# Spline node work unrolled over blocks of 128 rows, with one of three cube products on GpSimd and the norms in the same block

## The edit

The loops over the 20 blocks are unrolled. TensorE transposes straight from `agg` (four PSUM buffers, three blocks ahead) and waits for the scaled weights only after the first three transposes. GpSimd no longer copies rows: it clears a block of `agg` once that is transposed, and multiplies the squared `far` by `far`. ScalarE writes the distances of the next block ahead of the squares of this one. VectorE keeps the `near` cube and the subtraction, and takes the layer norm's variance per block. Behind the loop, in the same block, normalising, squared norms (14 on ScalarE, 6 on VectorE) and table stores run without a barrier between them; the call of `layernorm` and the stage `norms` go.

```diff
+    DVE_NORMS = tuple(range(2, W, 3))
+    ACT_NORMS = tuple(w for w in range(W) if w not in DVE_NORMS)
...
-        turn = [ctx.enter_context(nc.psum_tensor(f"n1_turn{b}", [P, D], FP32)) for b in range(2)]
+        turn = [ctx.enter_context(nc.psum_tensor(f"n1_turn{b}", [P, 512], FP32)) for b in range(4)]
...
             @block.gpsimd
             def _(pool):
-                for i in rounds(pool, W // 2):
-                    for b in range(2):
-                        w = i * 2 + b
-                        wait(pool, turned, w - 1)
-                        nc.gpsimd.tensor_copy(row[:, b, :], at(k.agg, w, D)).then_inc(brought, 1)
+                def cube_far(w):
+                    pool.wait_ge(far_sq, w + 1)
+                    nc.gpsimd.tensor_tensor(sq[:, w % 2, :, :], sq[:, w % 2, :, :], far[:, w % 2, :, :], ALU.mult).then_inc(far_cubed, 1)
+
+                for w in range(W):
+                    pool.wait_ge(turned, w + 1)
+                    nc.gpsimd.memset(k.agg[:, w, :], 0.0)
+                    cube_far(w)
...
+                def distances(w):
+                    act.wait_ge(turned, w + 1)
+                    wait(act, near_cubed, w - 1)
+                    for n in range(NB):
+                        last = F(near[:, w % 2, n, :], turn[w % 4][:, 0:D], ACT.Abs, bias=centre[:, n:n + 1], scale=2.0)
+                    last.then_inc(dist_in, 1)
+
+                def squares(w):
+                    act.wait_ge(far_in, w + 1)
+                    wait(act, basis_in, w - 1)
+                    F(sq[:, w % 2, :, :], far[:, w % 2, :, :], ACT.Square).then_inc(far_sq, 1)
+                    act.wait_ge(near_in, w + 1)
+                    F(sqn[:, w % 2, :, :], near[:, w % 2, :, :], ACT.Square).then_inc(near_sq, 1)
...
+                distances(0)
+                for w in range(W):
+                    if w + 1 < W:
+                        distances(w + 1)
+                    squares(w)
+                    silu(w)
+                act.wait_ge(var_in, W)
+                F(rstd[:, :], mv[:, :, 1], ACT.Sqrt, bias=eps[:, 0:1]).then_inc(root_in, 1)
+                for n, w in enumerate(ACT_NORMS):
+                    act.wait_ge(normed, w + 1)
+                    wait(act, squared, n - 1)
+                    F(junk[:, n % 2, :], k.xs[:, w, 0:D], ACT.Square, accum_out=k.xs[:, w, D:AW]).then_inc(squared, 1)
...
+                def clip(w):
+
+                    dve.wait_ge(dist_in, w + 1)
+                    wait(dve, far_cubed, w - 1)
+                    V.tensor_scalar(far[:, w % 2, :, :], near[:, w % 2, :, :], 2.0, 2.0, ALU.min, ALU.subtract).then_inc(far_in, 1)
+                    dve.wait_ge(far_in, w + 1)
+                    V.tensor_scalar(near[:, w % 2, :, :], near[:, w % 2, :, :], 1.0, 1.0, ALU.min, ALU.subtract).then_inc(near_in, 1)
+
+                def cube_near(w):
+                    dve.wait_ge(near_sq, w + 1)
+                    V.scalar_tensor_tensor(sqn[:, w % 2, :, :], sqn[:, w % 2, :, :], 4.0, near[:, w % 2, :, :], ALU.mult, ALU.mult).then_inc(near_cubed, 1)
+
+                def combine(w):
+                    dve.wait_ge(far_cubed, w + 1)
+                    dve.wait_ge(near_cubed, w + 1)
+                    wait(dve, multiplied, w - 1)
+                    V.tensor_tensor(basis[:, w % 2, :, :], sqn[:, w % 2, :, :], sq[:, w % 2, :, :], ALU.subtract).then_inc(basis_in, 1)
...
-                    nc.vector.tensor_tensor(sq[:, b, :, :], sq[:, b, :, :], far[:, b, :, :], ALU.mult).then_inc(cube_in, 1)
...
+                clip(0)
+                for w in range(W + 2):
+                    if w + 1 < W:
+                        clip(w + 1)
+                    if 1 <= w <= W:
+                        combine(w - 1)
+                    if 2 <= w:
+                        take(w - 2)
+                    if w < W:
+                        cube_near(w)
+                dve.wait_ge(root_in, 1)
+                link(V.reciprocal(rstd[:, :], rstd[:, :]))
+                for w in range(W):
+                    V.tensor_scalar(k.xs[:, w, 0:D], k.xs[:, w, 0:D], mv[:, w, 0:1], rstd[:, w:w + 1], ALU.subtract, ALU.mult).then_inc(normed, 1)
+                    if w in DVE_NORMS:
+                        n = DVE_NORMS.index(w)
+                        dve.wait_ge(normed, w + 1)
+                        wait(dve, summed, n - 1)
+                        V.tensor_tensor_reduce(out=junk2[:, n % 2, :], in0=k.xs[:, w, 0:D], in1=k.xs[:, w, 0:D], scale=1.0, scalar=0.0,
+                                               op0=ALU.mult, op1=ALU.add, accum_out=k.xs[:, w, D:AW]).then_inc(summed, 1)
-                link(nc.vector.memset(k.agg[:, :, :], 0.0))
...
             @block.tensor
             def _(pe):
-                pe.wait_ge(scaled, 1)
...
+                for w in range(3):
+                    turn_rows(w)
+                pe.wait_ge(scaled, 1)
+                for w in range(W):
+                    if w + 3 < W:
+                        turn_rows(w + 3)
+                    multiply(w)
+
+            @block.sync
+            def _(sp):
+                for w in range(W):
+                    if w in DVE_NORMS:
+                        sp.wait_ge(summed, DVE_NORMS.index(w) + 1)
+                    else:
+                        sp.wait_ge(squared, ACT_NORMS.index(w) + 1)
+                    sp.dma_start(k.x2_table[w * P:(w + 1) * P, :], k.xs[:, w, :]).then_inc(stored, 16)
+                sp.wait_ge(stored, 16 * W)
-    layernorm(nc, k, sem, "n1", None, None, 0, None)
...
-def norms(nc, k, sem):
...
-        phase(norms, sem)
```

More of the change, by code:

```diff
@@ L788, in tmp @@
             return ctx.enter_context(nc.sbuf_tensor(name, shape, dt))
+        eps = tmp("n1_eps", [P, 1])
+        junk2 = tmp("n1_junk2", [P, 2, D])
         centre = tmp("n1_centre", [P, NB])
-        row = tmp("n1_row", [P, 2, D])
-        aggT = tmp("n1_aggT", [P, 2, D])
+        mv = tmp("n1_mv", [P, W, 2])
+        rstd = tmp("n1_rstd", [P, W])
         siluT = tmp("n1_siluT", [P, 2, D])
+        junk = tmp("n1_junk", [P, 2, D])
         near = tmp("n1_near", [P, 2, NB, D])
@@ L797, in nodes_spline @@
         basis = tmp("n1_basis", [P, 2, NB, D])
-        turn = [ctx.enter_context(nc.psum_tensor(f"n1_turn{b}", [P, D], FP32)) for b in range(2)]
+        turn = [ctx.enter_context(nc.psum_tensor(f"n1_turn{b}", [P, 512], FP32)) for b in range(4)]
         prod = [ctx.enter_context(nc.psum_tensor(f"n1_prod{b}", [P, 512], FP32)) for b in range(2)]
[L800 to L803, removed]
+        (turned, silu_in, dist_in, near_in, far_in, far_sq, near_sq, near_cubed, far_cubed, basis_in, multiplied, xs_in, stats_in, var_in, root_in,
+         normed, squared, summed, stored, centred, ch, scaled) = (sem("n1_" + n) for n in (
+             "turned", "silu_in", "dist_in", "near_in", "far_in", "far_sq", "near_sq", "near_cubed", "far_cubed", "basis_in",
+             "multiplied", "xs_in", "stats_in", "var_in", "root_in", "normed", "squared", "summed", "stored", "centred", "ch", "scaled"))
         with nc.Block() as block:
@@ L813, in _ @@
+                for w in range(W):
+                    pool.wait_ge(turned, w + 1)
+                    nc.gpsimd.memset(k.agg[:, w, :], 0.0)
+                    cube_far(w)
             @block.scalar
             def _(act):
-                act.wait_ge(centred, 1)
[L816 to L828, removed]
+                F = nc.scalar.activation
@@ new lines, in silu @@
+                def silu(w):
+                    wait(act, multiplied, w - 1)
+                    F(siluT[:, w % 2, :], turn[w % 4][:, 0:D], ACT.Silu).then_inc(silu_in, 1)
+                act.wait_ge(centred, 1)
+                distances(0)
[6 more added lines that the diff above has]
+                F(rstd[:, :], mv[:, :, 1], ACT.Sqrt, bias=eps[:, 0:1]).then_inc(root_in, 1)
@@ L832, in _ @@
                 link = Chain(dve, ch)
-                link(nc.vector.tensor_scalar(centre[:, :], k.iota[:, 0:NB], -1.0, 3.0, ALU.mult, ALU.add))
-                nc.vector.tensor_copy(centre[:, :], centre[:, :]).then_inc(centred, 1)
+                V = nc.vector
+                link(V.memset(eps[:, :], LN_EPS))
+                link(V.tensor_scalar(centre[:, :], k.iota[:, 0:NB], -1.0, 3.0, ALU.mult, ALU.add))
+                V.tensor_copy(centre[:, :], centre[:, :]).then_inc(centred, 1)
                 for n in range(NB):
-                    last = nc.vector.scalar_tensor_tensor(k.wsp[:, n, :, :], k.wsp[:, n, :, :], 1.0 / 6.0, k.scaler[:, :, :], ALU.mult, ALU.mult)
+                    last = V.scalar_tensor_tensor(k.wsp[:, n, :, :], k.wsp[:, n, :, :], 1.0 / 6.0, k.scaler[:, :, :], ALU.mult, ALU.mult)
@@ L837, in _ @@
                 last.then_inc(scaled, 1)
-                def take(w, b):
+                def clip(w):
[4 more added lines that the diff above has]
+                    V.tensor_scalar(near[:, w % 2, :, :], near[:, w % 2, :, :], 1.0, 1.0, ALU.min, ALU.subtract).then_inc(near_in, 1)
@@ L840, in take @@
```

(32 more changed lines are left out.)

## The program it belongs to

```python
base = jax.nn.silu(agg) @ base_weight.T
sp = _b_splines(agg, grid)                       # 7 cubic basis functions of each of 256 features
scaled_w = spline_weight * spline_scaler[..., None]
spline_out = jnp.einsum('nik,oik->no', sp, scaled_w)
...
x = _layernorm(x + base + spline_out)            # eps 1e-5; next layer gathers rows of x and their squared norms
```

## Where the time went without the edit

| | |
|---|---|
| median of 3 runs | 4653.06 us |
| the profiled execution, its own time | 4671.89 us |
| span in the trace of that execution | 4670.0 us |
| granted TensorE clock, mean over the span | 0.942 of full speed |
| PE busy, share of the span | 3873.0 us (83%) |
| DVE busy | 3071.7 us (66%) |
| POOL busy | 2610.2 us (56%) |
| ACT busy | 1876.0 us (40%) |
| VectorE's add to `xs` (line 841) and statistics (line 843), mean of one | 0.42 us and 0.43 us |
| GpSimd's copy of rows (line 811) in the loop, mean of one | 1.02 us |

### Its profile

One profiled execution on the slowest core, in us unless ns is written; L12 is line 12 of the kernel. 1 busy time (PEld: TensorE's weight loads), 2 busy tenths in 40 slices (PEclk: granted clock), 3 DMA queues, 4 the chain that ended last, 5 costly groups with the idle time before them and its releaser, 6 DMA issues. The chain is left out here.

```text
span 4670.0 us, 103159 instructions
## 1 busy us (share of the span) xinstructions
PE 3873.0 (83%) x19982; PEld 3234.5 (69%) x19983; DVE 3071.7 (66%) x10349; ACT 1876.0 (40%) x5994; POOL 2610.2 (56%) x2771
## 2 busy tenths in 40 slices
PE   5999999759999999684777776752899999999993
PEld 4777777647777777573555555541699999999993
DVE  4444444436655555785777777775588888888887
ACT  0000000010000000464888888874355555555552
POOL 5777777517777777203666666620344455444441
PEclk7999999989999999886999999986999999999996
DMA  6888888517777777102333333310456665656652
GB/s 207 235 235 236 236 234 236 145 51 232 230 231 229 228 229 230 42 0 73 96 96 97 96 95 98 94 44 9 144 171 173 170 172 171 171 171 171 172 171 66
DMA packets 457136, 722.46 MB, mean 155 GB/s; under 512 B 76310, under 2 KB 347550, under 8 KB 456998
## 3 DMA queue, kind: packets, MB, share of 16 engines
q0 software_dynamic: 149696, 437.90, 34.5%
q1 hardware_dynamic: 259493, 239.79, 16.6%
q10 hardware_dynamic: 47808, 43.54, 2.7%
HBM read 664.35 MB, written 56.57 MB: 154 GB/s over the span
## 5 line engine op out<-in xcount | busy, mean ns | idle before, releaser
L357 POOL DMA_INDIRECT l_rows<-p_table,l_idx x664 | 630.1, 949 | 649.8 <-ACT l_idx L348 545.6
L348 ACT ACTIVATE l_idx<-src_t 128x2 int32 (+1 forms) x1339 | 263.8, 198 | 1531.7 <-DVE l_msg L744 779.7
L357 POOL DMA_INDIRECT l_rows<-x_table,l_idx x672 | 635.3, 945 | 379.5 <-ACT l_idx L348 202.6
L357 POOL DMA_INDIRECT l_rows<-h_table,l_idx x664 | 650.3, 979 | 212.4 <-issue 186.2
L357 POOL DMA_INDIRECT l_rows<-in_x,l_idx x664 | 629.5, 948 | 219.1 <-issue 192.2
L372 DVE TENSOR_TENSOR agg<-agg,l_seg 128x257 f32 (+1 forms) x1332 | 555.6, 417 | 205.6 <-issue 142.3
L1226 PE MATMUL l_seg<-l_scaled,l_hot 128*128 128x257 f32 x1344 | 412.0, 433 | 263.1 <-ACT l_scaled L1048 197.9
L1657 PE MATMUL l_p_core<-w,l_hidT 128*128 128x256 f32 x2656 | 627.1, 379 | 0.0
L1657 PEld LDWEIGHTS l_p_core<-w,l_hidT 128*128 128x128 f32 x2656 | 503.6, 190 | 67.2
L364 DVE TENSOR_SCALAR l_hot<-iota,rel_t 128x128 f32<-128x128 f32 (+1 forms) x1992 | 502.5, 303 | 6.1 <-PEq L1763 0.9
L1226 PEld LDWEIGHTS l_seg<-l_scaled,l_hot 128*128 128x128 f32 x1344 | 250.6, 207 | 347.5 <-ACT l_scaled L1048 313.3
(11 more groups left out here) (312 smaller groups left out, 8270.9 us busy)
## 6 DMA issues: line engine op xcount, KB each, us to landing
l_attr<-in_ea SPq DMA_DIRECT2D x664, 192.0 KB
l_attr<-in_ea SPq DMA_DIRECT2D x666, 64.0 KB
e_table<-l_made ACTq DMA_DIRECT2D x332, 128.0 KB
l_made<-e_table SPq DMA_DIRECT2D x332, 128.0 KB
l_rows<-x_table,l_idx POOLq DMA_INDIRECT x672
l_rows<-in_x,l_idx POOLq DMA_INDIRECT x664
l_rows<-h_table,l_idx POOLq DMA_INDIRECT x664
l_rows<-p_table,l_idx POOLq DMA_INDIRECT x664
```

Of the source, the lines that this page charges most:

```text
L348: nc.scalar.activation(idx[:, j, :], table_cols(k.src_t, u), ACT.Copy).then_inc(idx_set, 1)
L357: nc.gpsimd.indirect_dma_start(rows[:, j, e, :], None, table, bass.IndirectOffsetOnAxis(idx[:, j, e:e + 1], 0)).then_inc(gathered[j], 16)
```

## Measured

Change in run time: +1.1%.

The changed kernel takes 4714.15 us, the median of 6 runs (4707.3 to 4719.41), against 4657.92 us before in the same measurement (6 runs, 4645.13 to 4679.28): a ratio of 1.0112, 95% interval 1.0084 to 1.014. It is slower by 56 us. The profiled execution took 4717.6 us, its span 4715.6 us.

A forecast was written before the change was run, and what follows sets the result against it. VectorE was taken to bound the spline stage, with GpSimd's product holding it off in a ring of 12.9 us a block. Loop +50 us, front and tail -16 us, net +34, taken slightly lower: 4680 us, range 4625 to 4720.

The forecast's parts named there:

- +50 us for the loop: Spline stage: twenty blocks of 12.9 us and about 9 us of drain make 267 us, 50 more than before.
- The two engines exclude each other: Spline loop: VectorE and GpSimd do not run freely side by side; the long GpSimd product would hold VectorE off.
- GpSimd's product takes about 4 us: Spline block: GpSimd's two-input product estimated at 4 us, from a copy scaled by width to 2.8 us for one input.
- The ring of 12.9 us: Spline block: distances 2.7, clips 2.2, subtraction 2.0, GpSimd's product 4, near cube 2.0, in a ring through two `near` buffers.
- GpSimd's product 4 (over the add and the statistics): Term of the block's 12.9 us: GpSimd's product counts 4 us, with VectorE's add and statistics hidden under it.
- The loop of before: Unchanged spline stage: its 20 blocks take 217 us, 10.9 us each with fill and drain.
- VectorE sets the pace: Unchanged spline stage: VectorE bounds each block with two 1.1 us clips, three 2.0 us products, 0.85 us add and statistics.
- Front and tail: Around the spline loop: transposes not waiting for weight scaling save about 4 us, a shorter tail about 12 us.
- The way to the other side: Spline loop: GpSimd's product does not stop VectorE, ring 9.8 us, loop some 10 us shorter, about 4630 us; no separate chance.

## Looking back

### Why the prediction was mostly right, and which terms were off

The prediction gave 4680 us, 4625 to 4720, as +50 us for the loop and -16 us for front and tail. Measured: 4714.15 us, slower by 56 us than before. That lies near the upper end of the range, and +1.1% (0.8 to 1.4%) is in "slower by over 1%", to which the prediction gave 0.31, against 0.61 for "within 1%".

The main cause: GpSimd's product of `sq` and `far` runs 4.41 us per block and shuts VectorE out of the subtraction beside it, which takes 5.79 us instead of 2.02. With that one product put back on VectorE and all else of the change kept, the kernel took 4640.33 us, 74 us less (68 us by the ratios to before, since the two were measured at different times), and the period of a block fell from 13.64 to 9.88 us. That gives (13.64 - 9.88) x 20 = 75 us; in the traces the loop fell from 278.8 to 207.7 us. The 2.0 us product that the change took off VectorE was paid back with 3.8 us of waiting.

*The two engines exclude each other.* This step, read from a 0.40 us GpSimd copy that took 1.84 us beside a VectorE product, was right, and in the direction that the trace before could not show: VectorE waits for GpSimd too. It depends on what GpSimd does. With the product replaced by three memsets of the same tile, 5.44 us of GpSimd time that reads nothing, the subtraction took 2.02 us and the kernel 4638.14 us. The memsets also compute nothing, and no run separates reading from computing. The Trainium skill puts it on the reading in "SBUF — State Buffer", section "Who interferes with whom": a VectorE instruction with two SBUF inputs contends with a GpSimd instruction that reads SBUF, not with one that only writes it, and the port pair that the two engines share is an exclusive lock. The trace agrees, with 5.79 us beside the product against 2.02 us beside the memsets.

*GpSimd's product takes about 4 us.* The size was right: 3.99 us where the product was moved into a stretch in which VectorE idles, 4.41 us where it first waits out the rest of a clip. It was partly luck: scaled by width the copy gives 2.8 us, and the step from there to 4 us for a second input had no row behind it. "GPSIMD Engine Reference" in the Trainium skill, section "3.1 Elementwise — side-by-side cycle accounting", has 4497 ns for an add of two tensors with 2048 elements; scaled to 1792 that is an estimate of 3.9 us, and the measured 3.99 us agrees.

*The ring of 12.9 us.* As `near` has two buffers, the prediction had each block go round a ring: distances, two clips, subtraction and GpSimd's product, near cube, and the next distances. The ring itself was right: with a third buffer of `near`, which cuts it, the period fell to 11.03 us and the kernel took 4660.61 us. The step that failed is its term "GpSimd's product 4 (over the add and the statistics)", which let about 1 us of the product run at no cost. The product comes earlier, during the second clip, and goes ahead of the subtraction; the add and the statistics then come on top. The ring measured 13.64 us, 0.74 us more, 15 us in 20 blocks. Moving the product behind the near cube, into VectorE's wait for distances, gave 11.31 us and 4666.92 us.

*The loop of before, "the 20 blocks take 217 us".* This term, to be subtracted, was too long for the usual execution. It came from the trace of an execution of 4671.89 us, while the forecast was added to the median, 4653.06 us. Two more traces of the unchanged kernel show that its spline stage has two paces: 261.3 us in an execution of 4674.81 us and 240.1 us in one of 4651.74 us. The median, 4657.92 us, is nearer to the shorter one. Against that one the changed stage, 299.3 us, is 59 us longer, close to the measured difference; against the stage in the trace of 4671.89 us, 256.4 us, it is 43 us longer. Of the 22 us between the prediction's net +34 and the measured 56, this makes up about 10, and the loop after, 278.8 us in place of 267, about 12.

*VectorE sets the pace.* This premise holds at the shorter pace only: 9.17 us a block, with VectorE's two clips, three products, add and statistics adding up to 9.1 us. At the longer pace, 10.25 us, VectorE waits: between 1930 and 2100 us ScalarE's silu waited 25.8 us for TensorE's products in the execution of 4674.81 us, and VectorE 15.1 us for the distances that come behind the silu, against 2.8 and 2.3 us in that of 4651.74 us. What decides between the paces wasn't found.

*Front and tail.* Predicted about -4 and -12 us, measured -5.3 and -13.3 us: transposes before the weight scaling, no memset and no barriers in the tail. No run tests these one by one. Against them stands a price of the new order that the prediction did not have: with the product back on VectorE the ring still took 9.88 us a block, and the loop 207.7 us, 6 us more than the 201.4 us of the unchanged kernel at its shorter pace. What then remains is a gain, 0.9965 of the time before (0.9948 to 0.9983). A third buffer of `near` together with the product back on VectorE was not run.

*The way to the other side*, that GpSimd's product does not stop VectorE, would have given about 4630 us by the prediction; the run in which GpSimd only wrote, 4638 us, shows about what that would have been.

### What to carry to other kernels

Work moved from VectorE to GpSimd comes off VectorE's time only as far as VectorE, meanwhile, waits or does operations that GpSimd's work does not hold: here the operation next in line was held, and moving 2.0 us made a block 3.8 us longer. A long "busy" bar that ends one normal duration after another engine's bar may be a wait, so compare an operation's length with and without company before counting it as work. Take more than one trace of a kernel whose times scatter, and see which pace the baseline had, before a stretch of one trace is used as the term to subtract from.

### What the runs showed of the hardware

- VectorE's clips, which have one tensor input, are held too: with three buffers of `near` the first clip took 5.12 us instead of 1.09 us beside GpSimd's product. The add and the statistics never came right behind an operation during which that product began, so whether they are held is not shown.
- A GpSimd product that waits gets in ahead of the next VectorE operation even where that operation waits for nothing. With three buffers it came 0.94 us after the near cube had begun, grew to 4.89 us, which is 3.99 us and about that cube's rest, and the clip behind the cube was the one held. In all 20 blocks of that run the next VectorE operation was held.
- One program, the unchanged kernel, ran at two paces, and TensorE's granted clock went with them. At the shorter pace a block's products took 6.31 us at the upper level, 2.4 GHz (granted clock 1.00), after 1.7 to 1.8 us of idling. At the longer every second block's took 9.2 us after 3.09 us of idling, with a mean clock of 0.81, between the two levels; yet at the shorter pace, too, one block came after 3.09 us, and took 6.31 us. Thirty further times of the unchanged kernel on one chip fall into 4645.75 to 4658.22 us (23, granted clock over the whole span 0.947 to 0.950) and 4669.58 to 4678.56 us (7, 0.941 to 0.943), with none between; of the six beside the change one, 4661.95 us, lies between. The pace of the spline stage itself was read in three traces only, and whether the clock makes the pace or the pace the clock is not shown.
